# Another order of the expert steps in an attention and mixture-of-experts layer, and pads issued from two queues

## What was changed

It has five parts. The first slot's padding is split: SP issues the pads of experts 0 to 7, ScalarE's queue those of 8 to 15, after a wait for `pad_ready` and ahead of the load of the Gelu table. On TensorE, in the first three steps, `first_product(k)` stands before `turn_rows(k + 1)` and no longer behind it. On ScalarE `normalise_total` stands right behind `gelu`, ahead of `normalise_hidden` and `take_rows`. On DVE the first four steps (`first_step`, `FILL` = 4) measure a group and then compute its root at once, with nothing between the root's instructions. All later steps (`expert_step`) take the result first, then measure, then finish the root; the statistics of the total come behind the root's last step, and the aggregation is cut into two halves, each with a wait. Step 5 has no root to compute.

```diff
-            def pads(s):
-                for e0 in range(0, E, 4):
+            def pads(s, experts):
+                for e0 in experts:
...
-            pads(0)
+            pads(0, range(0, E // 2, 4))
...
-            pads(1)
+            pads(1, range(0, E, 4))
...
                 if within(k - 4):
                     second_product(k - 4)
+                if k < 3:
+                    first_product(k)
                 if within(k + 1):
                     turn_rows(k + 1)
-                if within(k):
+                if 3 <= k < GROUPS:
                     first_product(k)
...
+            ends = [act.alloc_register(f"end{i}") for i in range(4)]
+            act.wait_ge(pad_ready, 1)
+            for e0 in range(E // 2, E, 4):
+                act.load(ends, base_i[0:1, 0, e0:e0 + 4])
+                for i, r in enumerate(ends):
+                    e = e0 + i
+                    start = act.snap(r, min_val=e * REGION, max_val=e * REGION + N)
+                    act.dma_start(routed[0][bass.ds(start, P), :], pad_row[:]).then_inc(pad_in[0], 16)
             act.preload_act_table(ACT.Gelu)
...
                 if within(k - 3):
                     gelu(k - 3)
+                if second(k - 6):
+                    normalise_total(k - 6)
                 if within(k - 2):
                     normalise_hidden(k - 2)
                 if within(k + 1):
                     take_rows(k + 1)
-                if second(k - 6):
-                    normalise_total(k - 6)
...
+            FILL = 4
+
+            def root_alone(newton):
+                newton.guess(0, 0)
+                newton.guess(1, 0)
+                for _ in range(3):
+                    newton.square(0)
+                    newton.scale(0)
+                    newton.step(0)
+
+            def write_variance(k, lo, hi):
+                sync()
+                dve.tensor_scalar(row_var[:, k % 2, lo * CHUNK:hi * CHUNK].rearrange("p (b t) -> p b t", t=CHUNK),
+                                  row_mean_var[:, lo:hi, :, 1], EPS, None, ALU.add).then_inc(row_var_ready, 1)
+
+            def aggregate(side, tiles):
+                for t in tiles:
+                    then(dve.bn_aggr(row_mean_var[:, side, t, :], row_stats[:, side, t, :]))
+
+            def first_step(k):
+
+                dve.wait_ge(hidden_ready, k)
+                for t in range(CHUNK):
+                    measure(k, t)
+                sync()
+                aggregate(0, range(CHUNK))
+                write_variance(k, 0, 1)
+                root_alone(Root(k + 1))
+
             def expert_step(k):
-                a, g, newton = k - 1, k - 5, Root(k)
+                a, g = k - 1, k - 5
+                newton = Root(k if k > FILL + 1 else 0)
+                takes, measures = within(g), within(a)
                 newton.guess(0, 0)
-                if within(a):
+                await_result(k)
+                take_result(k, 0)
+                newton.guess(1, takes)
+                take_result(k, 1)
+                newton.square(takes)
+                take_result(k, 2)
+                newton.scale(takes)
+                take_result(k, 3)
+                newton.step(0)
+                if measures:
                     dve.wait_ge(hidden_ready, a + 1)
                 measure(k, 0)
...
+                newton.square(measures)
+                sync(behind=1)
+                if measures:
+                    aggregate(0, range(0, 2))
+                newton.scale(2 * measures)
+                if measures:
+                    sync(behind=1)
+                    aggregate(0, range(2, CHUNK))
+                newton.step(2 * measures)
                 if second(g):
                     dve.wait_ge(result_taken, g + 1)
                     for t in range(CHUNK):
                         then(dve.bn_stats(row_stats[:, 1, t, :], total_row[g % 2][:, t, :]))
-                    newton.step(CHUNK)
                     sync()
-                    for t in range(CHUNK):
-                        then(dve.bn_aggr(row_mean_var[:, 1, t, :], row_stats[:, 1, t, :]))
...
-            for k in range(1, GROUPS + 6):
+            for k in range(1, FILL + 1):
+                first_step(k)
+            for k in range(FILL + 1, GROUPS + 6):
                 expert_step(k)
```

More of the change, by code:

```diff
@@ L1324, in expert_step @@
                 newton.guess(0, 0)
-                if within(a):
+                await_result(k)
[8 more added lines that the diff above has]
+                if measures:
                     dve.wait_ge(hidden_ready, a + 1)
                 measure(k, 0)
-                newton.guess(1, 1 if within(a) else 0)
+                newton.square(measures)
@@ L1329, in expert_step @@
                 measure(k, 1)
-                newton.square(1 if within(a) else 0)
+                newton.scale(measures)
                 measure(k, 2)
-                newton.scale(1 if within(a) else 0)
+                newton.step(measures)
                 measure(k, 3)
-                newton.step(1 if within(a) else 0)
-                await_result(k)
-                for t in range(CHUNK):
[L1337 to L1349, removed]
+                newton.square(measures)
+                sync(behind=1)
[5 more added lines that the diff above has]
+                    aggregate(0, range(2, CHUNK))
@@ L1353, in expert_step @@
                         then(dve.bn_stats(row_stats[:, 1, t, :], total_row[g % 2][:, t, :]))
-                    newton.step(CHUNK)
                     sync()
-                    for t in range(CHUNK):
-                        then(dve.bn_aggr(row_mean_var[:, 1, t, :], row_stats[:, 1, t, :]))
-                else:
-                    newton.step(0)
-                sync()
-                lo, hi = 0 if within(a) else 1, 2 if second(g) else 1
+                    aggregate(1, range(CHUNK))
+                lo, hi = 0 if measures else 1, 2 if second(g) else 1
                 if lo < hi:
-                    dve.tensor_scalar(row_var[:, k % 2, lo * CHUNK:hi * CHUNK].rearrange("p (b t) -> p b t", t=CHUNK),
-                                      row_mean_var[:, lo:hi, :, 1], EPS, None, ALU.add).then_inc(row_var_ready, 1)
+                    write_variance(k, lo, hi)
             dve.wait_ge(table_ready, 1)
             sync()
-            for k in range(1, GROUPS + 6):
+            for k in range(1, FILL + 1):
+                first_step(k)
+            for k in range(FILL + 1, GROUPS + 6):
                 expert_step(k)
```

## What the kernel has to compute

```python
x = layernorm(x + attention(x))
logits = x_flat @ Wr + br                       # 8192 rows, 16 experts
topk_w, topk_idx = top_k(softmax(logits), 2)    # then topk_w / sum(topk_w)
h = gelu(layernorm(x_flat @ W1[e] + b1[e], g1[e], be1[e]))
expert_out = h @ W2[e] + b2[e]                  # 128 x 128 per expert
y = sum over the 2 chosen experts of topk_w * expert_out
x = layernorm(x + y)
```

## Baseline

| | |
|---|---|
| median of 3 runs | 612.55 us (611.25 to 613.53) |
| the profiled execution, its own time | 614.14 us |
| its span, first to last instruction | 612.2 us |
| mean granted TensorE clock | 0.905 |
| TensorE busy | 509.0 us, 83% |
| VectorE (DVE) busy | 450.9 us, 74% |
| ScalarE (ACT) busy | 361.1 us, 59% |
| GpSimd (POOL) busy | 337.1 us, 55% |
| the expert stage, from pad_ready to the last delivery | about 336 to 608 us of the span |

### One profiled run, no edit

How to read it: one execution, slowest core, us unless ns; L and a number is a source line. 1 busy time by engine, 2 the same in 40 slices (tenths; PEclk the granted TensorE clock), 3 DMA queues, 4 the chain that set the end, 5 groups by cost and what they waited for, 6 DMA issues and landing times.

```text
span 612.2 us, 12462 instructions
## 1 busy us (share of the span) xinstructions
PE 509.0 (83%) x3015; PEld 393.9 (64%) x3016; DVE 450.9 (74%) x2249; ACT 361.1 (59%) x868; POOL 337.1 (55%) x370
## 2 busy tenths in 40 slices
PE   9699999999999999999983579989998089888620
PEld 6577787777877778777762267777776067676420
DVE  3778788889888898888988236767775277877870
ACT  3567887576666766667643027656765076777730
POOL 1010235656455664556656742777777336667775
PEclk9999999999999999999997768979999677988755
DMA  5800000110001100011011454554341144545310
GB/s 184 252 3 2 1 9 28 37 37 22 24 28 36 36 23 23 28 37 35 28 33 34 139 138 113 151 148 121 98 108 49 41 116 137 139 139 148 97 41 1
DMA packets 54678, 43.84 MB, mean 72 GB/s; under 512 B 10826, under 2 KB 48410, under 8 KB 54609
## 3 DMA queue, kind: packets, MB, share of 16 engines
q1 hardware_dynamic: 45392, 25.98, 15.9%
q0 software_dynamic: 9216, 17.07, 8.5%
HBM read 22.73 MB, written 22.35 MB: 74 GB/s over the span
## 4 chain that ended last, share of the span: by engine, by line
PE 53%; DVE 17%; SPq 9%; issue 8%; ACT 5%; POOL 4%; DMA 3%; ACTq 1%; POOLq 0%; DVEq 0%
PE value_sum L572 9%; PE turned L552 8%; PE scores L472 4%; PE scores L474 4%; PE scores L473 4%; SPq L349 3%; PE work L581 3%; PE scores L711 3%; POOL out_dram L459 2%; PE value_sum L711 2%; SPq L331 2%; DVE raw_max L980 2%; PE value_sum L472 2%; DMA partial_rows<-row_out,row_in 2%; PE value_sum L474 2%
## 5 line engine op out<-in xcount | busy, mean ns | idle before, releaser
L423 POOL DMA_INDIRECT routed_rows<-x,place x128 | 124.2, 970 | 62.2 <-issue 34.4
L459 POOL DMA_INDIRECT out_dram<-row_out,row_in x80 | 78.7, 983 | 47.7 <-issue 24.4
L459 POOL DMA_INDIRECT partial_rows<-row_out,row_in x80 | 78.7, 983 | 42.5 <-issue 21.7
L773 ACT ACTIVATE probs<-scores,minus_max 128x1024 f32<-128x1024 f32 x64 | 71.6, 1119 | 29.9 <-DVE minus_max L982 29.4
L980 DVE TENSOR_REDUCE raw_max<-scores 128x1 f32<-128x1024 f32 x64 | 78.0, 1219 | 12.0 <-PE scores L474 11.8
L872 ACT ACTIVATE normed<-scores,row_rstd 128x128 f32<-128x128 f32 x160 | 45.6, 368 | 62.1 <-DVE row_rstd L1281 60.6
L1292 DVE BATCH_NORM_STATS2 row_stats<-scores 128x6 f32<-128x128 f32 x160 | 44.7, 292 | 49.3 <-PE scores L711 49.2
L784 ACT COPY pT<-turned 128x512 f32<-128x512 f32 x64 | 37.4, 584 | 69.4 <-PE turned L552 69.0
L882 ACT ACTIVATE actT<-turned,g_cols 128x128 f32<-128x128 f32 x160 | 60.3, 464 | 19.1 <-PE turned L725 19.0
L552 PE MATMUL turned<-ident,probs 128*128 128x128 f32 x512 | 66.5, 273 | 3.7 <-ACT probs L773 3.6
L552 PEld LDWEIGHTS turned<-ident,probs 128*128 128x128 f32 x512 | 59.2, 141 | 13.5 <-ACT probs L773 6.4
(11 more groups left out here) (232 smaller groups left out, 1190.2 us busy)
## 6 DMA issues: line engine op xcount, KB each, us to landing
row_in<-routed_rows SPq DMA_DIRECT2D x160, 66.0 KB, 1.9
partial_in<-partial_rows SPq DMA_DIRECT2D x80, 64.0 KB
x_tok<-in_L_attn_x_dram SPq DMA_DIRECT2D x8, 512.0 KB, 4.2
routed_rows<-pad_row SPq DMA_DIRECT2D x32, 66.0 KB
routed_rows<-x,place POOLq DMA_INDIRECT x128, 2.3
partial_rows<-row_out,row_in POOLq DMA_INDIRECT x80
out_dram<-row_out,row_in POOLq DMA_INDIRECT x80
partial_rows<-pad_row SPq DMA_DIRECT2D x16, 64.0 KB
```

The source lines that it names most:

```text
L423: pool.indirect_dma_start(routed[s], bass.IndirectOffsetOnAxis(ap=place[rows_buffer(C)][:, t, s:s + 1], axis=0), x1[rows_buffer(C)][:, t, ...
L459: pool.indirect_dma_start(target, bass.IndirectOffsetOnAxis(ap=index, axis=0), row_out[g % OUT_BUFFERS][:, t, :], None, bounds_check=size ...
L773: act.activation(probs[s % 2][:], scores[s % 2][:].rearrange("p a b -> p (a b)"), ACT.Exp, bias=minus_max[:, s % 2:s % 2 + 1], accum_out=t ...
```

## A guess before measuring

GpSimd's indirect DMAs were taken to bound the kernel; 8 us from start and fill plus 2 us from the later steps, off the 612.55 us median, gave 602.5 us, range 595 to 609 (own range 599 to 606).

## Timing with the edit

Change in run time: -1.1%.

The changed kernel took 606.16 us (median of 6 runs, 603.11 to 606.91), the kernel before in the same call 612.52 us (6 runs, 611.25 to 613.53). The ratio on record is 0.9886, with a 95% interval of 0.986 to 0.9912 (the quotient of the two medians is 0.9896): faster by 6.4 us, where 10 were forecast. The time lies inside the range (595 to 609) and 0.16 us outside the forecast's own range (599 to 606).

The account below looks back on a forecast made before the run.

Parts of the forecast that it names:

- What bounds the kernel: Expert stage: GpSimd's indirect DMAs bound it; phase 1 is a fixed 102.8 us, so time saved ahead passes through whole.
- Start: Pads in two queues, before the first transposes: row loads earlier, transposes at about 349.0 instead of 352.81, 3.8 us gained.
- Rest of the fill: First transposes to GpSimd's first delivery: product before the next transposes and root alone gain 4.2 us.
- the sum at the low clock: Fill with TensorE at 1.2 GHz throughout: first result at 373.0, first delivery at 375.1, a gain of 3.4 us.
- the high sum: Fill with TensorE at 2.4 GHz throughout: first result at 364.2, first delivery at 366.4, a gain of 12.1 us.
- Root alone: not the path: DVE's root in the fill: even at 5.85 us, normed rows ready by 359.1, about when TensorE needs them.
- Turn: From phase 1's last delivery to phase 2's first: new DVE and ScalarE orders bring it 0.7 us sooner.
- Gaps: GpSimd's 7.1 us of gaps in phase 2: shrink by 1.3 us, since SP's queue binds next.
- Everything fits: Rival: high clock through the fill and SP not in the way, 12.1 + 6 us off, 594.5 us; chance 0.15.
- Pads no sooner: Rival: ScalarE issues slowly or transfers share the DMA engines, the start's 3.8 us are lost, 606.3 us; chance 0.14.
- TensorE held up by normalise_total ahead: Rival: in the steps TensorE waits longer for normed rows, a step grows by 0.7 us, 618 us; chance 0.05.
- Fill low, steps stay: Rival: fill runs at the low clock, later steps gain nothing, 3.4 us in all, 609.2 us; chance 0.07.

Follow-up runs that it names:

- e3: Kernel before with only the later DVE steps (results first, from step 1 on) and ScalarE's new order: 604.61 us, ratio 0.9862.
- e2: Kernel before with only the fill part: new product order on TensorE and root alone in DVE's first four steps; 614.33 us, ratio 1.0018.
- e9: Changed kernel with the whole old fill: TensorE's old product order, no steps with the root alone; 602.32 us, ratio 0.9845.
- after: The changed kernel itself, all five parts together, against the kernel before: 606.16 us, ratio 0.9886.
- e7: Changed kernel plus four matmuls nobody reads ahead of each of the first three products, to keep TensorE busy: 601.91 us, ratio 0.9834.
- e10: Changed kernel with partial rows first in SP's queue, expert numbers loaded early and the added matmuls in the fill: 595.77 us, ratio 0.9741.
- e12: Changed kernel with partial rows first, early expert numbers and added matmuls, but without the root-alone steps: 595.30 us, ratio 0.9723.
- e6: Changed kernel with expert numbers loaded into TensorE's registers ahead of the waits for inT and actT: 602.98 us, ratio 0.9843.
- e8: Changed kernel with TensorE's old product order in the fill, root alone kept: 605.36 us, ratio 0.9883.
- e4: Changed kernel with ScalarE's old order, the total normalised behind the hidden rows and inT: 614.14 us, ratio 1.0028.
- e5: Changed kernel with SP's queue reordered: partial rows of four groups first, row loads ten groups ahead instead of seven; 600.74 us, ratio 0.9807.
- e1: Kernel before with only the first slot's pads split between SP's and ScalarE's queues: 609.07 us, ratio 0.9929.
- e11: Changed kernel with the whole old fill, partial rows first in SP's queue and early expert numbers, no added matmuls: 596.62 us, ratio 0.9756.

## Review

### Why the prediction was right, and where its size was off

- **What bounds the kernel**: right. Phase 1 took the same 101.8 us in every kernel but e3, which has 0.8 us of gaps in it, so what comes off ahead of it passes through whole.
- **Start, 3.8 us forecast, 2.9 measured**: the term that was off is the landing time of 2.15 us, carried over unchanged. ScalarE's queue issued as fast as SP's, as chosen. But with both at work the DMA engines were at 0.91 and the last pad needed 4.11 us. The share of 0.51 was read as room for both halves; the work of 9.4 us at 0.51, 4.8 us, did fit into 6.3, but the last transfer took nearly twice as long. The Trainium skill, DMA: Bandwidth & Descriptors, section "Issuing engines are not separate DMA queues", says that a second issuer saves the issue time alone; that is what was seen. From the release until the last pad was on its way it took 10.39 us before (346.20 - 335.81) and 5.35 after (340.68 - 335.33): 5.0 us of issue saved, 2.0 given back in landing. The slack of 1.0 us that the prediction allowed the pads took up half of that.
- **Rest of the fill, 4.2 us forecast, 1.6 measured**: this is the term that made the gain too large, and its mechanism is wrong too. The prediction credits the new product order, at a clock that is high for part of the way. With the root alone this order gains nothing (e2), and pads and steps without them leave a fill of 20.97 us from the first transposes to the first delivery (e9), against 24.08 with them (after) and 25.71 before. What shortens the fill in e3 is for the larger part the take that no longer stands behind a measurement, which the prediction names in passing and gives no price. That the total still fell into the range is in part luck: the later steps gave more than forecast.

  As to its size: I took the middle between the sum at the low clock and that at the high clock, because the warm-up would hand over at the high level. It did for the transposes (0.63 us, starting at 349.39), but the first product already ran at the low level, 2.08 us. From the first transposes to the first delivery the sums gave 26.1 and 17.4; 24.1 was measured. The new order leaves TensorE idle while ScalarE copies, and e7 shows that the clock stays high if that time is filled, for 0.5%. With it filled the high sum nearly holds: the first result 15.7 to 17.0 us behind the first transposes in e7, e10 and e12, where the sum has 15.2. A second term was short too: copy and hand-offs were put at 0.75 us, but from the start of the copy to the bias matmul it was 1.43 (350.11 to 351.54), most of the difference the register loads that e6 moves.
- **"Root alone: not the path"**: wrong, on the side that I did not look at. I asked when the normed rows are ready; but four serial roots also keep DVE from the first take. In after that is 1.0 us, in e8 3.4, in e10 2.3.
- **Turn, 0.7 forecast, 1.1 measured**: right in sign and place, and in its terms. e4 takes them apart: without ScalarE's new order the turn is 17.94 us, 0.45 longer than before (0.75 were forecast for DVE's order), and ScalarE's order takes 1.54 off that (1.47 forecast).
- **Gaps, 1.3 forecast, 2.0 measured**: right in mechanism. With the turn that makes 3.0 us of the at most 3.1 that the prediction left while SP's queue stays as it is. By the same rule from the new start of group 33's partial rows, 548.92 + 3.48 + 5.5 + 41.23, phase 2 ends at 599.1; it ended at 598.56 + 1.29 = 599.9. e5 shows that SP's queue was what remained: with its new order the gaps go to zero, GpSimd's stop among them.
- **The rivals.** Everything fits (594.5): refuted by the low clock and by SP, and nearly reached by e10 and e12, which remove these two (and move the register loads, e12 the root alone too). Pads no sooner (606.3): half true through shared engines, and that its time was hit is chance: most of the start came, and over half of the fill was lost. TensorE held up by normalise_total ahead (618): refuted; the clock in phase 2 rose to 0.93, and it is the old order that costs 8 us (e4). Fill low, steps stay (609.2): its first half came true up to 364 us, its second not.

### What to carry to other kernels

Before reordering a fill, write down for each engine what it does while the next one works: an order that shortens one group's way can leave TensorE idle at every hand-off and at the low clock, and a forecast should then lean to the low sum (here 26.1 and 17.4 us, and 24.1 measured). An engine that is to take results first must not have a fixed block of other work ahead of the first of them. When a step's order is improved, ask which queue feeds it, and at what rate; here reordering SP's queue was worth 5.4 us, nearly as much as the whole change.

### What the runs showed that was not expected

- The clock's rise in the fill is not the same in two executions of the same instructions on TensorE: at 356 us in e5, between 364 and 366 in after and in e4.
- GpSimd's unexplained stop in phase 2 (2.18 us; 2.06 in e3 and 1.73 in e6) stands at the second delivery of group 28 in before, after and in e1 to e4 and e6 to e9, at times between 533.8 and 547.4 us. It is absent in e5, e10, e11 and e12, the four with the new order in SP's queue. What it is stays open.
- ScalarE's queue issued a pad as fast as SP's: eight in 4.74 us against 4.66.
- Loading a group's expert numbers into TensorE's registers stood on the path for 0.5 to 0.7 us per product in the fill (idle time 1.28 to 1.52 us in after, 0.77 to 0.82 in e6), inside what the trace calls "issue".
